# Pairs of tokens in one wide product, and the end of a chunk spread over the next, in a Kronecker mixture of experts

## What was changed

Two neighbouring pairs go into one first product: 64 stationary rows by 128 columns (2 tokens by 2x32), with 128 moving columns (2 tokens by 64), into a 128x128 block of PSUM, of which the two 64x64 blocks on the diagonal are read. The half of the partitions and the half of the rows are now told apart by two banks (`first_bank(g) + r2`). For each group VectorE copies partitions 0 to 63 and ScalarE partitions 64 to 127, where each copied every second group whole. The second products take their operands in the order that this leaves. Gelu covers two groups at a time. VectorE's end of a chunk is cut up: statistics go between the copies of the next chunk's second gather phase, variance, scale and shift and the normalisations between the copies of its first up products; ScalarE's square root goes into its up stage. The one-hot rows of the next chunk are made after the up products, the plain ones ahead of the gated ones, and at the start the routing of the later chunks is spread over the first gathers. The core of the diff:

```diff
         def first_bank(g):
-            return g % RING
-
-        def second_bank(g):
-            return (g // 2 + 2) % (RING // 2) * 2 + g % 2
+            return g % (RING // 2) * 2
+
+        def second_bank(d, o):
...
                     pe.wait_ge(y_kept, c * GROUPS // 4)
+                for g in range(GROUPS):
+                    if g >= 3:
+                        pe.wait_ge(mid_act, c * GROUPS + g - 2)
+                        pe.wait_ge(mid_dve, c * GROUPS + g - 2)
+                    for i in range(G // 2):
+                        pair = g * G + 2 * i
+                        for r2 in range(2):
+                            half = slice(r2 * W2, (r2 + 1) * W2)
+                            mm = pe.matmul(ring[:, first_bank(g) + r2, i * P:(i + 1) * P],
+                                           xb[half, pair:pair + 2, :].rearrange("p n x -> p (n x)"),
+                                           g1[half, pair:pair + 2, :].rearrange("p n f -> p (n f)"), start=True, stop=True)
+                    mm.then_inc(s1_ready, 1)
                 for d in range(DOUBLES):
-                    if d >= 3:
-                        pe.wait_ge(mid_act, c * DOUBLES + d - 2)
-                        pe.wait_ge(mid_dve, c * DOUBLES + d - 2)
-                    for i in range(G):
-                        for o in range(2):
-                            g = 2 * d + o
-                            pair = g * G + i
-                            for r2 in range(2):
-                                half, to = slice(r2 * W2, (r2 + 1) * W2), (r2 + o) % 2 * W2
-                                mm = pe.matmul(ring[to:to + W2, first_bank(g), i * W2:(i + 1) * W2], xb[half, pair, :],
-                                               g1[half, pair, :], start=True, stop=True)
-                            if i == G - 1:
-                                mm.then_inc(s1_ready, 1)
-                for d in range(DOUBLES):
-                    pe.wait_ge(mid_act, c * DOUBLES + min(d + 6, DOUBLES))
-                    pe.wait_ge(mid_dve, c * DOUBLES + min(d + 6, DOUBLES))
+                    pe.wait_ge(mid_act, c * GROUPS + min(d + 14, GROUPS))
+                    pe.wait_ge(mid_dve, c * GROUPS + min(d + 14, GROUPS))
                     if d >= 3:
                         pe.wait_ge(biased, c * GROUPS + 2 * (d - 2))
                     for i in range(G):
                         for o in range(2):
-                            g = 2 * d + o
-                            pair = g * G + i
                             for r2 in range(2):
-                                at = (r2 + o) % 2 * W2
-                                mm = pe.matmul(ring[r2 * W2:(r2 + 1) * W2, second_bank(g), i * W2:(i + 1) * W2],
-                                               g2[at:at + W2, pair, :], mid[at:at + W2, pair, :], start=True, stop=True)
+                                at, unit = o * W2, r2 * W2 + d * G + i
+                                mm = pe.matmul(ring[r2 * W2:(r2 + 1) * W2, second_bank(d, o), i * W2:(i + 1) * W2],
+                                               g2[at:at + W2, unit, :], mid[at:at + W2, unit, :], start=True, stop=True)
                             if i == G - 1:
                                 mm.then_inc(s2_ready, 1)
...
             pe.wait_ge(hot_u_ready, 1)
             turn_hot_u(0)
+            gather_up(0, 0)
+            pe.wait_ge(hot_u_ready, 2)
             turn_hot_u(1)
-            gather_up(0, 0)
             for c in range(CHUNKS):
...
+        def first_of(g):
+            return ring[:, first_bank(g):first_bank(g) + 2, :].rearrange("p r (i o f) -> p o r i f", o=2, f=W2)
+
+        def mid_of(g):
+            return mid[:, :, :].rearrange("p (r m) f -> p r m f", r=2)[:, :, g * G // 2:(g + 1) * G // 2, :]
...
             def up(c):
-                for g in range(0, GROUPS, 2):
+                for g in range(GROUPS):
                     act.wait_ge(s1_ready, c * GROUPS + g + 1)
-                    act.copy(mid[:, g * G:(g + 1) * G, :].rearrange("p n f -> p (n f)"), ring[:, first_bank(g), :]
-                             ).then_inc(mid_act, 1)
-                for g in range(GROUPS):
-                    act.wait_ge(biased, c * GROUPS + g + 1)
-                    act.activation(ht[:, :, g * G:(g + 1) * G], ht[:, :, g * G:(g + 1) * G], ACT.Gelu).then_inc(h_ready, 1)
-
-            def keep_hot_u(c):
+                    act.copy(mid_of(g)[W2:P, :, :, :], first_of(g)[W2:P, 1, :, :, :]).then_inc(mid_act, 1)
+                    if g == 4:
+                        if c:
+                            root(c - 1)
+                        act.activation(warm[:, :], eps[:, :], ACT.Gelu)
+                for d in range(DOUBLES):
+                    act.wait_ge(biased, c * GROUPS + 2 * d + 2)
+                    act.activation(ht[:, :, 2 * d * G:2 * (d + 1) * G], ht[:, :, 2 * d * G:2 * (d + 1) * G], ACT.Gelu
+                                   ).then_inc(h_ready, 1)
+
+            def keep_plain(c):
                 act.wait_ge(hot_u_turned, 2 * c + 1)
                 if c:
                     act.wait_ge(gathered, gather_number(c - 1, 1, JOBS))
                 act.copy(ohu[:, 0, :, :, :].rearrange("p r k n -> p (r k n)"), ring[:, RING - 2, :]).then_inc(ohu_ready, 1)
+
+            def keep_gated(c):
                 act.wait_ge(hot_u_turned, 2 * c + 2)
-                kept = ohu[:, 1, :, :, :].rearrange("p r k (m o i) -> p r k m o i", o=2, i=G)
-                got = ring[:, RING - 1, :].rearrange("p (r k m o i) -> p r k m o i", r=2, k=K2, o=2, i=G)
-                act.copy(kept[:, :, :, :, 0, :].rearrange("p r k m i -> p (r k) m i"),
-                         got[:, :, :, :, 0, :].rearrange("p r k m i -> p (r k) m i"))
-                for r2 in range(2):
-                    last = act.copy(kept[:, r2, :, :, 1, :], got[:, 1 - r2, :, :, 1, :])
+                for half in range(2):
+                    last = act.copy(ohu[:, 1, half, :, :].rearrange("p k (r m) -> p k r m", r=2),
+                                    ring[:, RING - 1, :].rearrange("p (r k m o) -> p o k r m", r=2, k=K2, o=2)[:, half, :, :, :])
                 last.then_inc(ohu_ready, 1)
...
-            keep_hot_u(0)
+            keep_plain(0)
             act.wait_ge(blanked, 1)
             gather(0, 0)
+            keep_gated(0)
             act.wait_ge(gap_ready, 2)
...
+            def best_up(b):
+                chain.step(dve.max(best_u[:, b, :], up_logits_of(b)))
+
+            def place_up(b):
+                chain.step(dve.max_index(place_u[:, b, :], best_u[:, b, :], up_logits_of(b)))
+
+            def gap_up(first, last):
                 best, gap = best_u[:, first:last, :], gap_u[:, first:last, :]
                 dve.tensor_tensor(gap[:, :, 0:1], best[:, :, 0:1], best[:, :, 1:2], ALU.subtract)
                 dve.tensor_tensor(gap[:, :, 1:2], best[:, :, 1:2], best[:, :, 0:1], ALU.subtract).then_inc(gap_ready, 1)
-                for b in range(first, last):
-                    chain.step(dve.max_index(place_u[:, b, :], best_u[:, b, :], logits[b]))
-                chain.settle()
+
+            def index_up(first, last):
                 chain.link(dve.tensor_scalar(idx_u[:, first:last, :], place_u[:, first:last, 0:K2], 1.0, None, ALU.mult))
 
+            def pick_more(phase, i):
+                if i < BLOCKS - 2:
+                    (best_up, place_up)[phase](2 + i)
+                elif i == BLOCKS - 2:
+                    chain.settle()
+                    (gap_up, index_up)[phase](2, BLOCKS)
+
             def hot_up(c):
+                both = iota[:, :].unsqueeze(1).to_broadcast([P, 2, E])
+                for r2 in range(2):
+                    for k in range(K2):
+                        last = dve.tensor_scalar(hot_u[:, 0, r2, k, :, :], both, idx_u[:, 2 * c + r2, k:k + 1], None, ALU.is_equal)
+                last.then_inc(hot_u_ready, 1)
                 if c:
                     dve.wait_ge(gate_ready, 2)
                 else:
                     dve.wait_ge(gate_ready, 1)
-                both = iota[:, :].unsqueeze(1).to_broadcast([P, 2, E])
                 for r2 in range(2):
                     for k in range(K2):
-                        expert = idx_u[:, 2 * c + r2, k:k + 1]
-                        dve.tensor_scalar(hot_u[:, 0, r2, k, :, :], both, expert, None, ALU.is_equal)
-                        last = dve.tensor_scalar(hot_u[:, 1, r2, k, :, :], both, expert,
+                        last = dve.tensor_scalar(hot_u[:, 1, r2, k, :, :], both, idx_u[:, 2 * c + r2, k:k + 1],
                                                  gate_u[:, 2 * c + r2, k:k + 1], ALU.is_equal, ALU.mult)
                 last.then_inc(hot_u_ready, 1)
 
@@ -2483,19 +2503,28 @@
                     dve.wait_ge(gathered, g + 1)
                     dst, src = gather_into(phase, g, i)
                     dve.tensor_copy(dst, src).then_inc(kept_dve, 1)
+                    if c == 0 and phase < 2:
+                        pick_more(phase, i // 2)
```

(110 more changed lines are left out.)

## The program it belongs to

```python
def kmoe(x_flat, W_router, A, B, scale, bias, d_in1, d_in2, d_out1, d_out2, top_k):
    logits = x_flat @ W_router.T
    vals, idx = jax.lax.top_k(logits, top_k)
    probs = jax.nn.softmax(vals, axis=-1)
    xs = x_flat.reshape(-1, d_in1, d_in2)
    Ag, Bg = A[idx], B[idx]
    Y = jnp.einsum('nkoi,nij,nkpj->nkop', Ag, xs, Bg)
    out = jnp.einsum('nkop,nk->nop', Y, probs).reshape(-1, d_out1 * d_out2)
    return out * scale + bias
h = kmoe(x_flat, W_up, A_up, B_up, ..., 32, 32, 64, 64, 2)   # 1024 rows of 1024
h = jax.nn.gelu(h, approximate=False)
y = kmoe(h, W_down, A_down, B_down, ..., 64, 64, 32, 32, 2)
x = layernorm(x + y)                                          # x is (4, 1024, 256)
```

## Where the time went without the edit

| | |
|---|---|
| time, median of 3 runs | 2478.97 us (2478.17 to 2482.77) |
| the profiled execution: its time, its span | 2488.4 us, 2486.6 us |
| TensorE (PE) busy over the span | 2251.2 us, 91% |
| VectorE (DVE) busy | 1781.5 us, 72% |
| ScalarE (ACT) busy | 1350.4 us, 54% |
| GpSimd (POOL) busy | 334.0 us, 13% |
| mean granted clock of TensorE | 0.962 of full speed |

### One profiled run, no edit

How to read it: one execution, slowest core, us unless ns; L and a number is a source line. 1 busy time by engine, 2 the same in 40 slices (tenths; PEclk the granted TensorE clock), 3 DMA queues, 4 the chain that set the end, 5 groups by cost and what they waited for, 6 DMA issues and landing times. The chain is left out here.

```text
span 2486.6 us, 53501 instructions
## 1 busy us (share of the span) xinstructions
PE 2251.2 (91%) x22582; PEld 1313.4 (53%) x22582; DVE 1781.5 (72%) x2953; ACT 1350.4 (54%) x2322; POOL 334.0 (13%) x191
## 2 busy tenths in 40 slices
PE   7999999999999888799999999977998779696867
PEld 4532222222222166367777777775664367575655
DVE  1878888888888167499999999983577655565645
ACT  4467777777777756364555555444132354444433
POOL 4300000000000001300000000000204464342420
PEclk9999999999999999899999999998999989898988
DMA  7453233232220020100000000001002311111110
GB/s 187 129 78 46 27 39 40 27 44 35 27 27 1 8 77 1 34 1 1 1 1 1 1 1 1 1 3 38 1 1 97 121 45 45 45 45 47 43 45 19
DMA packets 83707, 88.80 MB, mean 36 GB/s; under 512 B 18947, under 2 KB 67750, under 8 KB 82342
## 3 DMA queue, kind: packets, MB, share of 16 engines
q1 hardware_dynamic: 83494, 85.79, 16.2%
HBM read 60.19 MB, written 25.17 MB: 34 GB/s over the span
## 5 line engine op out<-in xcount | busy, mean ns | idle before, releaser
L420 DVE TENSOR_REDUCE top<-scores 128x1 f32<-128x1024 f32 x512 | 602.8, 1218 | 110.0 <-PE scores L256 109.9
L403 ACT ACTIVATE XT<-front 128x512 f32<-128x512 f32 x1024 | 552.8, 600 | 154.8 <-PE front L267 142.3
L267 PE MATMUL front<-qs,ks 99*128 99x512 bf16 x1024 | 348.2, 384 | 9.3 <-ACT XT L403 5.0
L256 PE MATMUL scores<-ks,qs 96*128 96x512 bf16 x1024 | 343.1, 382 | 4.9 <-DVE top L420 4.9
L267 PEld LDWEIGHTS front<-qs,ks 99*128 99x128 bf16 x1024 | 97.7, 97 | 326.3 <-ACT XT L403 236.1
L1090 DVE SCALAR_TENSOR_TENSOR both<-both,picks,expd 128x1024 f32<-128x1024 f32 x128 | 162.6, 1283 | 0.0
L1010 ACT ACTIVATE act_t<-pw_e 128x1024 f32<-128x1024 f32 x32 | 32.8, 1026 | 234.5 <-PE pw_e L920 234.5
L256 PEld LDWEIGHTS scores<-ks,qs 96*128 96x128 bf16 x1024 | 100.5, 98 | 100.5 <-DVE top L420 12.1
L1083 DVE TENSOR_TENSOR both<-sim 128x1024 f32<-128x1024 f32 x128 | 150.6, 1219 | 0.0
L981 ACT ACTIVATE expd<-both,shift 128x1024 f32<-128x1024 f32 x128 | 138.1, 1140 | 4.3 <-DVE both L1083 3.8
L898 PE MATMUL pg<-XT,spare 128*128 128x512 f32 x256 | 123.9, 607 | 9.3 <-DVE early L1029 9.3
(11 more groups left out here) (334 smaller groups left out, 3793.4 us busy)
## 6 DMA issues: line engine op xcount, KB each, us to landing
qs<-q_parts SPq DMA_DIRECT2D x96, 128.0 KB, 6.9
ks<-k_parts SPq DMA_DIRECT2D x96, 128.0 KB, 7.4
hot_d<-kept_xt SPq DMA_DIRECT2D x112, 64.0 KB, 2.1
q_parts<-spare SPq DMA_DIRECT2D x16, 384.0 KB, 3.0
k_parts<-spare SPq DMA_DIRECT2D x16, 384.0 KB, 2.9
X<-in_x SPq DMA_DIRECT2D x8, 512.0 KB, 8.8
kept_x<-Z SPq DMA_DIRECT2D x4, 1024.0 KB, 3.9
kept_xt<-XT SPq DMA_DIRECT2D x8, 512.0 KB, 3.5
```

The lines of the kernel that those rows point to most:

```text
L256: mm = pe.matmul(scores[:, slot, half * CH:(half + 1) * CH], qs[0:STACK, u % SLOTS, h, q * P:(q + 1) * P], ks[0:STACK, u % SLOTS, h, half ...
L267: pe.matmul(scores_t[:, n % BANKS, :], ks[0:ROWS, u % SLOTS, h, kb * P:(kb + 1) * P], qs[0:ROWS, u % SLOTS, h, qh * CH:(qh + 1) * CH], sta ...
L403: act.activation(probs[:, t % DEPTH, h, :], scores_t[:, n % BANKS, :], ACT.Exp, scale=float(HD) ** -0.5).then_inc(probs_ready, 1)
L420: dve.tensor_reduce(top[:, n % TOPS:n % TOPS + 1], scores[:, slot, :], AX.X, ALU.max).then_inc(job_read, 1)
```

## Measured

Run time went down by 0.61%.

| | before | after |
|---|---|---|
| time, median | 2478.97 us (2474.86 to 2482.77, 5 runs) | 2464.42 us (2461.82 to 2466.74, 5 runs) |
| ratio after to before | | 0.9939, 95% interval 0.9926 to 0.9952 |
| the same, measured again later | 2479.9 us (11 runs) | 2462.67 us (6 runs); ratio 0.9932, interval 0.9916 to 0.9948 |
| profiled execution, span | 2486.6 us | 2462.6 us |

The kernel is 14.6 us faster by the medians. The profiled spans differ by more, 24.0 us, and part of that lies outside the change: the routing product that opens the layer starts at 1973.3 us in the one trace and at 1969.2 us in the other. The profiled execution of the kernel before, 2488.4 us, also took longer than any of its 32 timed ones (the highest was 2485.14 us), while that of the kernel after is its median.

What follows compares the result with a forecast made beforehand. TensorE was taken to bound the kernel where the change acts, except at the turns between chunks. Terms -19 - 2.5 + 8 - 4 + 3 + 2 = -12.5 us gave 2466 us, range 2457 to 2475 us.

Steps and rivals of the forecast that it cites:

- The turns: At three turns between chunks: TensorE's 6.31 us wait behind VectorE's copies, and some low clock, come back, -19 us.
- The start: At the start: TensorE's 5.59 us wait for VectorE's hot rows shrinks until GpSimd's spreading becomes the next wait, -2.5 us.
- The wide product: Up products: first 66 ns each, 17.0 against 15 us, +8 us; second may save one gap a chunk, -4 us.
- VectorE level with TensorE in the first up products: Up stage: VectorE's 1.05 us step matches TensorE's 1.06 us; variance and slip add 1 us in three chunks, +3 us.
- The Gelu over two groups: Before routing: the doubled Gelu lengthens the tail by an estimated 0.45 us a chunk, +2 us.
- The strongest way to the other side: New up stage: VectorE paces, second products 5 us later a chunk, no gap saved, about 2486 us; slower given 0.04.

## Looking back

### Why the prediction was right in its sum and wrong in two terms

The prediction was 2466 us, in a range of 2457 to 2475 us; the kernel takes 2464.4 us. The main cause of the gain is what it named first: the statistics, the variance and the normalisations no longer hold VectorE in one piece at the three turns between chunks, where TensorE had stood 6.3 us for the gather copies, and the gathers there became 20.1 us shorter. A second gain, which it had forecast as a loss, comes from the wide first product. But two terms missed, with errors of opposite sign, and that they cancel, so that the sum came out nearly right, is luck.

- **The turns, forecast -19 us: right.** The gathers of chunks 1 to 3 took 92.4 us before and 72.3 us after, -20.1 us. With the end of a chunk in one piece again, and all else of the change kept, the wait of 6.37 us came back and the gathers took 20.4 us more. The slow clock counted on is in it too: 256 gather records after the wait took 5.83 us before, at a granted clock of 0.71, and two blocks of 128 now take 4.6 us at 1.00.
- **The start, forecast -2.5 us: near.** The wait for the one-hot rows fell from 5.59 to 3.89 us and the first gather started 2.6 us sooner after the routing logits were turned. About 1.1 us was given back in chunk 0's gathers, where the gated rows are now turned between the two phases.
- **The wide product, forecast +8 - 4 = +4 us: wrong, a gain of 3 to 9 us.** The first step that failed was the price of a wide product, "66 ns each" and so 17.0 us a chunk, taken from the down products. Here 256 records took 14.9 us, 58 ns each. The second was pricing the idle issue (idle time of TensorE that no other engine ends) stage by stage. With each wide product made as two small ones the first products became 7.4 us shorter and the unchanged second products 15.5 us longer, 8.1 us more together; about 6 us of the 15.5 are matmuls at a lower granted clock, the rest gaps. That half the instructions in the one stage let the fetch of instructions get further ahead for the next is a reading of this, not shown apart. The prediction had allowed one saved gap of 1 us a chunk for it. In time, with the end of a chunk in one piece, the wide product is worth 8.8 us (2477.97 to 2469.16 us); with the end spread it is worth 2.9 us (2467.28 to 2464.42 us), which the intervals do not tell from nothing.
- **VectorE level with TensorE in the first up products, forecast +3 us: wrong in cause and too small, about +10 us.** VectorE kept up: it waited 0.15 to 0.21 us for TensorE at most copies of the first half of the stage, and in the second half it took 0.92 us a step, without idle time, beside 0.93 us of TensorE, which did not stop. What held the ring was ScalarE, with two table loads of 1.28 us and the root between copies, 1.7 us of stop in each of chunks 1 to 3; with one load left the stop was 0.42 us. With the end in one piece the first products took 14.9 us instead of 16.5 us. The other half was not in the forecast at all: normalising later moves the store of the result and the load of the next residual from the last gathers and the first products (DMA shares 0.77 and 0.26) into the second products (0.64), and these are made of small matmuls with idle issue between blocks. With the end in one piece the second products took 5.6 us less; with the spreading kept and only this traffic held back they took 45.5 us in three chunks against 52.0 and 55.1 us in two traces with it.
- **The Gelu over two groups, forecast +2 us: right in size.** The wait of TensorE for the last Gelu was 2.08, 2.46, 2.09 and 2.09 us in the four chunks and is 2.58, 2.41, 2.95 and 2.52 us: 0.4 us more on average.

Put together from the traces: turns -20, wide product -8, given back in the up stages +10, start and the rest about -2, together -20 us, of which the medians show -14.6 and, measured again later, -17.2 us. With both parts undone, the end of a chunk in one piece and small products, the kernel took 2477.97 us, 0.9999 of the time before with an interval of 0.9989 to 1.0009, so all else in the change is worth less than 3 us either way. What stays open is the difference between the 20 us of the traces and the 15 to 17 us of the medians, and so whether the two gains add up in full. One profiled execution stands for each kernel; that of the kernel before took 2488.4 us, 9.4 us over its median and more than any timed one, the second up products alone differed by 2.8 us between two traces of the same kernel, and 4 us of the 24 us between the spans arose ahead of the layer. So the traces are likely to overstate the gain.

The strongest way to the other side, VectorE pacing the stage and every gap kept, 2486 us, did not come about: VectorE did not pace the stage, and the wide product saved time where every gap had been assumed to stay.

### What to carry to other kernels

Work that leaves the critical path takes its DMA traffic and its table loads with it: look at what the stage it moves into is short of before placing it. Where a stage has idle issue after every block of 127 or 128 matmul records, count instructions over the whole stretch, not per stage; a product with twice the columns and unread blocks can win with half the instructions, and the gain may show in the stage behind it. A forecast that is right in its sum is not thereby right in its terms; only undoing the parts one by one showed that two of them had cancelled. And when effects of a few us are read from single traces, see first where each profiled execution lies among the timed ones.

### What the runs showed of the hardware

- Float32 products of 64 rows by 128 columns with 128 moving columns ran at 58 ns a record in the first up products, at full granted clock (7.42 us for 128 records, DMA share 0.01; 14.93 us for 256 at shares up to 0.32). In the down products 48 records of the same form in a row took 3.19 us, 66 ns each, also at full granted clock and beside a DMA share of 0.86. What makes the difference is not shown.
- Products of 64x64 with 64 moving columns leave idle issue after each 127 or so records: mostly 1.1 to 2.1 us with quiet DMA engines (share 0.02), up to 2.7 and 3.35 us with a share of 0.6, and 4.37 us where the stage ahead had also been one of small products. With the traffic held back the second up products of three chunks took 45.5 us instead of 52.0 and 55.1 us. The queue that the page calls "instruction" moved 155 packets and 2.54 MB with small products and 147 packets and 2.41 MB with wide ones, so 8 packets fewer for 2048 instructions fewer. The Trainium skill, page "Runtime: NRT & Kernel Launch", section "Instruction fetch mechanics", says that instructions are refilled in 16 KiB blocks of 256 over a DMA queue of the sequencer; the trace agrees with a gap after every 127 or so matmul records, to which as many records of weight loads belong, and with 8 packets for 2048 instructions. The same section calls the cost of crossing such a block mostly hidden. If these gaps are that crossing, as their spacing suggests, the measured 1.1 to 2.1 us say otherwise for such short products.
- The granted clock in the first up products of chunk 2, after the wait at the turn, was 0.77 of full speed on average before and 1.00 after, a mixture of the levels of 1.2 and 2.4 GHz in the first case and the higher one alone in the second. With small products and the wait gone it was 0.88, and with wide products and the wait in place it was 1.00. So the low clock of this stage went with the small products and the gaps between their blocks (3.09 us before), not with the wait at the turn; the gather records right behind that wait ran at 0.71.
